# Field-pair products: two neighbouring samples on each partition, stores in 32 KB runs

## What was changed

A partition now holds two neighbouring samples. A load of A or B brings a pair of blocks, 2 MB, in runs of 16 KB, and there are two slots of such pairs. A product buffer holds four fields, 32 KB per partition, in four buffers rather than eight; VectorE still writes two fields with one instruction, and a store of 4 MB follows every second one. In a store the runs of neighbouring partitions lie 512 KB apart, since every other sample belongs to the other half of the pair. Loads of the next pair but one are issued after the 16 stores of a pair. The load of W is split in two parts by fields, in runs of 2 KB, and is staged in the last product buffer; the first samples of A and B are loaded apart from the second ones. The early store of a single field is gone.

```diff
-    IN_SLOTS = 2
+    PAIR = 2
+    PAIR_SLOTS = 2
+    IN_SLOTS = PAIR * PAIR_SLOTS
     TRIPS = BLOCKS // IN_SLOTS
...
-    OUT_SLOTS = 8
-    CHUNK = FIELDS * FE
+    OPS = GROUP // FIELDS
+    OUT_SLOTS = 4
+    ROUNDS = GROUPS // OUT_SLOTS
+    CHUNK = GROUP * FE
...
-    a_dram = A.rearrange("(n p) f e -> n p (f e)", p=P)
-    b_dram = B.rearrange("(n p) f e -> n p (f e)", p=P)
-    w_dram = W.rearrange("(g s) (h r) e -> (s h) g (r e)", s=GROUP, r=D_ROWS)
-    out_dram = out.rearrange("(n p) (c r) e -> n c p (r e)", p=P, c=CHUNKS)
+    a_dram = A.rearrange("(n p s) f e -> n p (s f e)", p=P, s=PAIR)
+    b_dram = B.rearrange("(n p s) f e -> n p (s f e)", p=P, s=PAIR)
+    w_dram = W.rearrange("(g s) (h r) e -> g (s h) (r e)", g=W_PARTS, r=W_RUN)
+    out_dram = out.rearrange("(n p s) (c r) e -> n s c p (r e)", p=P, s=PAIR, c=GROUPS)
...
-            def load_a(n, s):
+            def load_pair(n, s):
                 sp.dma_start(a_in[:, s, :], a_dram[n, :, :]).then_inc(a_loaded[s], 16)
-
-            def load_b(n, s):
                 sp.dma_start(b_in[:, s, :], b_dram[n, :, :]).then_inc(b_loaded[s], 16)
...
+            def trip(t, prefetch):
+                for s in range(PAIR_SLOTS):
+                    n = t * PAIR_SLOTS + s
+                    for h in range(PAIR):
+                        m = n * PAIR + h
+                        for c in range(GROUPS):
+                            sp.wait_ge(multiplied, (m * GROUPS + c + 1) * OPS)
+                            sp.dma_start(out_dram[n, h, c, :, :],
+                                         products[:, c % OUT_SLOTS, :]).then_inc(stored[c % OUT_SLOTS], 16)
                     if prefetch:
-
-                        sp.wait_ge(a_transposed, n * GROUPS + GROUPS)
-                        load_a(n + IN_SLOTS, s)
-                        load_b(n + IN_SLOTS, s)
+                        sp.wait_ge(a_transposed, (n + 1) * PAIR * GROUPS)
+                        load_pair(n + PAIR_SLOTS, s)
...
+            load_w(0)
+            sp.dma_start(a_in[:, 0, 0:FE], a_dram[0, :, 0:FE]).then_inc(a_first_loaded, 16)
+            load_w(1)
+            sp.dma_start(b_in[:, 0, 0:FE], b_dram[0, :, 0:FE]).then_inc(b_first_loaded, 16)
+            sp.dma_start(a_in[:, 0, FE:PAIR * FE], a_dram[0, :, FE:PAIR * FE]).then_inc(a_loaded[0], 16)
+            sp.dma_start(b_in[:, 0, FE:PAIR * FE], b_dram[0, :, FE:PAIR * FE]).then_inc(b_loaded[0], 16)
+            for n in range(1, PAIR_SLOTS):
+                load_pair(n, n)
...
+                    for g in range(GROUPS):
+                        slot = g % OUT_SLOTS
+                        dve.wait_ge(projected, n * GROUPS + g + 1)
+                        if first and g == OUT_SLOTS - 1:
+                            dve.wait_ge(w_transposed, W_PARTS * W_BANKS)
+                        if not (first and g < OUT_SLOTS):
+                            dve.wait_ge(stored[slot], 16 * (n * ROUNDS + g // OUT_SLOTS))
+                        for q in range(OPS):
+                            p_part = proj[g % PROJ_SLOTS][:, q * FIELDS * E:(q + 1) * FIELDS * E].rearrange(
+                                "p (r f e) -> p r f e", f=1, e=E).to_broadcast([P, FIELDS, F, E])
+                            o = products[:, slot, q * FIELDS * FE:(q + 1) * FIELDS * FE].rearrange(
+                                "p (r f e) -> p r f e", f=F, e=E)
+                            nc.vector.tensor_tensor(o, p_part, b_all, ALU.mult).then_inc(multiplied, 1)
```

More of the change, by code:

```diff
@@ L28, in bass_field_pair_products @@
     BLOCKS = BATCH // P
-    IN_SLOTS = 2
+    PAIR = 2
+    PAIR_SLOTS = 2
+    IN_SLOTS = PAIR * PAIR_SLOTS
     TRIPS = BLOCKS // IN_SLOTS
     BANK = 512
-    GROUP = BANK // P
+    GROUP = 4
     GROUPS = F // GROUP
     PROJ_SLOTS = 4
-    W_ROWS = P // GROUP
-    D_ROWS = E // W_ROWS
     FIELDS = 2
-    CHUNKS = F // FIELDS
-    GROUP_CHUNKS = GROUP // FIELDS
-    OUT_SLOTS = 8
-    CHUNK = FIELDS * FE
-    a_dram = A.rearrange("(n p) f e -> n p (f e)", p=P)
-    b_dram = B.rearrange("(n p) f e -> n p (f e)", p=P)
-    w_dram = W.rearrange("(g s) (h r) e -> (s h) g (r e)", s=GROUP, r=D_ROWS)
-    out_dram = out.rearrange("(n p) (c r) e -> n c p (r e)", p=P, c=CHUNKS)
+    OPS = GROUP // FIELDS
+    OUT_SLOTS = 4
+    ROUNDS = GROUPS // OUT_SLOTS
+    CHUNK = GROUP * FE
+    W_PARTS = 2
+    W_FIELDS = F // W_PARTS
+    W_BLOCKS = P // W_FIELDS
+    W_RUN = E // W_BLOCKS
+    W_PER_BANK = BANK // P
+    W_BANKS = W_RUN // W_PER_BANK
+    a_dram = A.rearrange("(n p s) f e -> n p (s f e)", p=P, s=PAIR)
+    b_dram = B.rearrange("(n p s) f e -> n p (s f e)", p=P, s=PAIR)
+    w_dram = W.rearrange("(g s) (h r) e -> g (s h) (r e)", g=W_PARTS, r=W_RUN)
+    out_dram = out.rearrange("(n p s) (c r) e -> n s c p (r e)", p=P, s=PAIR, c=GROUPS)
     with ExitStack() as ctx:
@@ L59, in bass_field_pair_products, with w_in @@
         ident = sb("ident", [P, P])
-        w_in = sb("w_in", [P, GROUPS, D_ROWS * E])
         w_t = sb("w_t", [E, F, E])
-        a_in = sb("a_in", [P, IN_SLOTS, FE])
-        b_in = sb("b_in", [P, IN_SLOTS, FE])
+        a_in = sb("a_in", [P, PAIR_SLOTS, PAIR * FE])
+        b_in = sb("b_in", [P, PAIR_SLOTS, PAIR * FE])
         a_t = sb("a_t", [E, 2, GROUP * P])
         products = sb("products", [P, OUT_SLOTS, CHUNK])
+        def w_in(g, r):
+            col = (g * W_RUN + r) * E
+            return products[:, OUT_SLOTS - 1, col:col + E]
         w_psum = [pb(f"w_psum{i}", [E, BANK]) for i in range(2)]
@@ L72, in bass_field_pair_products @@
         ident_ready = sem("ident_ready")
-        w_first_loaded = sem("w_first_loaded")
-        w_rest_loaded = sem("w_rest_loaded")
+        w_loaded = [sem(f"w_loaded{g}") for g in range(W_PARTS)]
+        a_loaded = [sem(f"a_loaded{s}") for s in range(PAIR_SLOTS)]
+        b_loaded = [sem(f"b_loaded{s}") for s in range(PAIR_SLOTS)]
         a_first_loaded = sem("a_first_loaded")
         b_first_loaded = sem("b_first_loaded")
-        a_loaded = [sem(f"a_loaded{s}") for s in range(IN_SLOTS)]
-        b_loaded = [sem(f"b_loaded{s}") for s in range(IN_SLOTS)]
         w_transposed = sem("w_transposed")
@@ L84, in bass_field_pair_products @@
         multiplied = sem("multiplied")
-        first_field_multiplied = sem("first_field_multiplied")
-        first_field_stored = sem("first_field_stored")
         stored = [sem(f"stored{s}") for s in range(OUT_SLOTS)]
@@ L100, in _, with load_w @@
         def _(sp):
-            def load_a(n, s):
+            def load_w(g):
+                col = g * W_RUN * E
+                sp.dma_start(products[:, OUT_SLOTS - 1, col:col + W_RUN * E],
+                             w_dram[g, :, :]).then_inc(w_loaded[g], 16)
+            def load_pair(n, s):
                 sp.dma_start(a_in[:, s, :], a_dram[n, :, :]).then_inc(a_loaded[s], 16)
-            def load_b(n, s):
                 sp.dma_start(b_in[:, s, :], b_dram[n, :, :]).then_inc(b_loaded[s], 16)
[L107 to L119, removed]
-                    if prefetch:
-                        sp.wait_ge(a_transposed, n * GROUPS + GROUPS)
-                        load_a(n + IN_SLOTS, s)
-                        load_b(n + IN_SLOTS, s)
@@ L128, in _ @@
[L128 to L138, removed]
+            def trip(t, prefetch):
[7 more added lines that the diff above has]
+                                         products[:, c % OUT_SLOTS, :]).then_inc(stored[c % OUT_SLOTS], 16)
+                    if prefetch:
+                        sp.wait_ge(a_transposed, (n + 1) * PAIR * GROUPS)
+                        load_pair(n + PAIR_SLOTS, s)
@@ L139, in _, with copy_w @@
+            trip(0, True)
             with sp.Fori(1, TRIPS - 1) as t:
-                trip(t, False, True)
-            trip(TRIPS - 1, False, False)
-            sp.wait_ge(first_field_stored, 16)
+                trip(t, True)
+            trip(TRIPS - 1, False)
             for s in range(OUT_SLOTS):
-                sp.wait_ge(stored[s], 16 * (BLOCKS * CHUNKS // OUT_SLOTS))
+                sp.wait_ge(stored[s], 16 * BLOCKS * ROUNDS)
         @block.scalar
         def _(act):
[L148 to L155, removed]
+            def copy_w(i):
+                g, j = i // W_BANKS, i % W_BANKS
+                r0 = j * W_PER_BANK
+                act.wait_ge(w_transposed, i + 1)
+                nc.scalar.copy(
+                    w_t[:, g * W_FIELDS:(g + 1) * W_FIELDS, :].rearrange(
+                        "e s (h r) -> e r s h", r=W_RUN)[:, r0:r0 + W_PER_BANK],
+                    w_psum[i % 2][:, :].rearrange("e (r s h) -> e r s h", r=W_PER_BANK, s=W_FIELDS),
+                ).then_inc(w_copied, 1)
@@ L156, in group, with copy_a @@
+            def copy_a(k, g, first):
                 act.wait_ge(a_transposed, k + 1)
@@ L163, in trip @@
                     for g in range(GROUPS):
-                        group((t * IN_SLOTS + s) * GROUPS + g, g, first_trip and s == 0)
+                        first = first_trip and s == 0
```

(55 more changed lines are left out.)

## The computation

```python
# A, B: (2048, 32, 64)   W: (32, 64, 64)
proj = jnp.einsum('bfe,fde->bfd', inputs_A, W)
B_, F_, E_ = inputs_A.shape
p = proj[:, :, None, :] * inputs_B[:, None, :, :]
return p.reshape(B_, F_ * F_, E_)
```

## The kernel as it stood

| What | Before |
|---|---|
| median of 3 runs | 1358.94 us (1358.54 to 1361.59) |
| span of the profiled execution | 1354.7 us |
| VectorE busy | 1129.5 us (83%) |
| TensorE matmul busy | 381.2 us (28%) |
| ScalarE busy | 78.5 us (6%) |
| DMA queue of loads and stores | 42960 packets, 570.97 MB, 99.6% |
| chain that ended last | DMA 77%, VectorE 17% |

### Profiler output for the unedited kernel

How to read it: one execution, slowest core, us unless ns; L and a number is a source line. 1 busy time by engine, 2 the same in 40 slices (tenths; PEclk the granted TensorE clock), 3 DMA queues, 4 the chain that set the end, 5 groups by cost and what they waited for, 6 DMA issues and landing times.

```text
span 1354.7 us, 5238 instructions
## 1 busy us (share of the span) xinstructions
PE 381.2 (28%) x1552; PEld 298.1 (22%) x1552; DVE 1129.5 (83%) x257; ACT 78.5 (6%) x137; POOL 0.7 (0%) x6
## 2 busy tenths in 40 slices
PE   6333322323223232232222322223222332223200
PEld 4222212212222122222222222222222222222200
DVE  7999979879798897988979789797897978979980
ACT  2100000000000000000000000000000000000000
POOL 0000000000000000000000000000000000000000
DMA  9999999999999999999999999999999999999996
GB/s 375 432 402 430 430 426 431 418 432 431 421 430 417 431 431 424 432 417 432 431 421 432 415 432 429 425 432 413 432 429 427 432 414 433 427 425 431 432 431 278
DMA packets 42968, 571.07 MB, mean 422 GB/s; under 512 B 4688, under 2 KB 5840, under 8 KB 6224
## 3 DMA queue, kind: packets, MB, share of 16 engines
q1 hardware_dynamic: 42960, 570.97, 99.6%
HBM read 34.08 MB, written 536.87 MB: 421 GB/s over the span
## 4 chain that ended last, share of the span: by engine, by line
DMA 77%; DVE 17%; issue 2%; PE 0%; SPq 0%; ACT 0%; DVEq 0%
DMA out_dram<-products 77%; DVE products L248 17%; DMA w_in<-in_L_rec_W_dram 0%; PE proj L201 0%; DVE products L246 0%; SPq L118 0%; PE t_psum L189 0%; PE w_psum L181 0%; ACT a_t L159 0%; SPq L129 0%; DVEq L233 0%; DVEq L236 0%
## 5 line engine op out<-in xcount | busy, mean ns | idle before, releaser
L248 DVE TENSOR_TENSOR products<-proj,b_in 128x4096 f32<-128x4096 f32 (+1 forms) x256 | 1127.3, 4415 | 180.3 <-DMA out_dram<-products 180.1
L201 PE MATMUL proj<-w_t,a_t 64*128 64x64 f32 x1024 | 250.7, 423 | 893.4 <-DVE products L248 889.0
L201 PEld LDWEIGHTS proj<-w_t,a_t 64*128 64x128 f32 x1024 | 227.6, 325 | 950.7 <-DVE products L248 758.4
L159 ACT COPY a_t<-t_psum 64x512 f32<-64x512 f32 x128 | 74.1, 579 | 1170.5 <-PE t_psum L189 1170.5
L189 PE MATMUL t_psum<-ident,a_in 128*64 128x128 f32 x512 | 135.7, 418 | 1.6 <-DMA a_in<-in_r_inputs_A_dram 1.6
L189 PEld LDWEIGHTS t_psum<-ident,a_in 128*64 128x64 f32 x512 | 69.0, 158 | 26.4 <-DMA a_in<-in_r_inputs_A_dram 2.0
L246 DVE TENSOR_TENSOR products<-proj,b_in 128x2048 f32<-128x2048 f32 x1 | 2.3, 2292 | 10.0 <-PE proj L201 10.0
L181 PE MATMUL w_psum<-ident,w_in 128*64 128x128 f32 x16 | 5.0, 417 | 6.8 <-DMA w_in<-in_L_rec_W_dram 6.8
L152 ACT COPY w_t<-w_psum 64x256 f32<-64x256 f32 x8 | 3.1, 384 | 25.1 <-PE w_psum L181 25.1
L181 PEld LDWEIGHTS w_psum<-ident,w_in 128*64 128x64 f32 x16 | 1.5, 142 | 7.6 <-issue 5.7
L152 ACT ACT_TABLE_LOAD x1 | 1.3, 1283 | 0.7 <-PEq L266 0.7
## 6 DMA issues: line engine op xcount, KB each, us to landing
out_dram<-products SPq DMA_DIRECT2D x255, 2048.0 KB, 34.6
a_in<-in_r_inputs_A_dram SPq DMA_DIRECT2D x15, 1024.0 KB, 36.9
b_in<-in_r_inputs_B_dram SPq DMA_DIRECT2D x15, 1024.0 KB, 39.1
out_dram<-products SPq DMA_DIRECT2D x2, 1024.0 KB, 8.3
b_in<-in_r_inputs_B_dram SPq DMA_DIRECT2D x2, 512.0 KB, 5.1
a_in<-in_r_inputs_A_dram SPq DMA_DIRECT2D x1, 896.0 KB, 10.0
w_in<-in_L_rec_W_dram SPq DMA_DIRECT2D x1, 448.0 KB, 8.3
a_in<-in_r_inputs_A_dram SPq DMA_DIRECT2D x1, 128.0 KB, 4.3
```

The source lines that it names most:

```text
L159: nc.scalar.copy(a_t[:, g % 2, :], t_psum[g % 2][:]).then_inc(a_copied, 1)
L201: last = nc.tensor.matmul(proj[g % PROJ_SLOTS][:, q * E:(q + 1) * E], a_t[:, g % 2, q * P:(q + 1) * P], w_t[:, g * GROUP + q, :], start=Tr ...
L248: nc.vector.tensor_tensor(o[:, r0:FIELDS], p_chunk[:, r0:FIELDS], b_all[:, r0:FIELDS], ALU.mult).then_inc(multiplied, 1)
```

## On the chip

Faster: a run takes 1.4% less time than it did.

The kernel after takes 1340.07 us (median of 4 runs, 1339.07 to 1340.79), the kernel before 1358.74 us beside it (1356.14 to 1361.59): ratio 0.9864, interval 0.9845 to 0.9882. That is 18.7 us less, where 9 were forecast. The profiled execution took 1339.82 us, with a span of 1338.0 us.

The account below looks back on a forecast made before the run. The prediction took the kernel to be bound by its transfers, with the queue always full. From 1358.9 us it took 8 us for cheaper loads and 1 us for longer stores, giving 1350 us, range 1336 to 1367.

Parts of the forecast that it names:

- Loads are priced by the packet, so half as many give back 8 us: Prefetched loads among the stores: 16 KB instead of 8 KB packets, half as many, give back about 8 us.
- The forecast's 16.5 us for all loads: Load slices of the page: about 15 GB/s less in 14 slices of 33.9 us costs 16.5 us in all.
- Stores at 432 GB/s are at a ceiling, so 32 KB runs give 1 us: Stores in 32 KB runs: engines look to be at a ceiling, so 0 to 4 us gained, likeliest 1.
- The opening is 0: Before the first store: 8.9 MB of loads queue instead of 4.7 MB, first product ready before they drain, so 0.
- The uneven end I leave as it is: End of the run: some 12 us of full rate lost to engines finishing unevenly, taken as unchanged.
- rows 512 KB apart spread worse over the memory, 1366 us: Store writes: rows 512 rather than 256 KB apart lose about 1.2%, some 15 us, giving 1366 us; slower given 0.25.
- The queue stayed full: Store queue: VectorE makes 4 MB in 8.8 us, the queue needs 9.7 us, so it stays full.
- VectorE stayed off the sum: VectorE's products: it waits for free buffers, so neither it nor TensorE enters the sum.

## Looking back

### Why the prediction was wrong in its sum

The forecast was 1350 us, 9 us faster, by 8 us from cheaper loads and 1 us from longer stores, with nothing for the opening and the uneven end. The kernel took 1340.1 us, 18.7 us faster than 1358.7. Direction and bound were right; the terms of the sum were not.

- **The main cause.** The kernel ends when the slowest of the 16 DMA engines ends, and the change takes time from that engine in two ways of about equal size. Stores in 32 KB runs and 4 MB transfers, with everything else of the change in place and the loads still one block at a time, brought 8.8 us (1348.7 to 1339.9 us). The remainder of the change without longer stores and without paired loads, that is the opening, the staging of W and the placing of neighbouring samples, brought 10.0 us (1358.7 to 1348.7 us). The loads in pairs brought nothing on top of that (1339.9 and 1340.1 us). The shares depend on the order: with the loads already in pairs, the longer stores brought 4.8 us (1344.9 to 1340.1 us).
- **Where the time went, by the completions of the two profiled runs.** The average engine was done 14.5 us earlier. Some 6.5 us of this are the pace of plain stores (9.69 us for 4 MB rather than twice 4.87), 6.8 us the steps with loads (10.1 us more than as many bytes of stores before, 3.3 us after), and the rest, about 1 us, includes the opening. The slowest engine was 8.4 rather than 10.9 us behind the average one, which makes 17.0 us between these two runs.
- **"Loads are priced by the packet, so half as many give back 8 us": this step failed.** With the loads broken into 8 KB runs again, in the same transfers, the kernel took 1339.6 us; with stores of 16 KB, loads after every pair of blocks took 1345.6 us in transfers of 1 MB with 8 KB runs and 1344.9 us in transfers of 2 MB with 16 KB runs. Stretches with loads are slower (411 to 424 GB/s with either run length), but not by the number of load packets. They did get cheaper, by nearly the 8 us that were forecast, and that is luck: there were twelve blocks of loads among the stores rather than fourteen, and 4 MB of loads cost the average engine 0.55 us among 32 KB stores, where it cost 1.27 us among 16 KB ones. Why longer stores make the loads between them cheaper is not shown. The forecast's 16.5 us for all loads was too much as well: it took the slices with loads at 413 to 418 GB/s, and they run from 402 to 427. With stores of 16 KB, issuing loads after every pair of blocks rather than every block was worth 3.2 to 3.9 us (1348.7 against 1345.6 and 1344.9); with stores of 32 KB it was worth nothing.
- **"Stores at 432 GB/s are at a ceiling, so 32 KB runs give 1 us": this step failed by its size.** They gave 4.8 to 8.8 us. Two packets of 16 KB still cost more than one of 32 KB. The same 32 KB took four packets of 309 ns (1236 ns), two of 611 (1222 ns) or one of 1213 ns. With 4 MB transfers throughout, the kernel took 1368.6, 1346.4 and 1340.1 us for runs of 8, 16 and 32 KB. It does not matter whether the two 16 KB packets lie apart in the output or follow each other (1346.4 and 1346.3 us). From 16 to 32 KB the average engine ended 12.2 us earlier (1339.3 to 1327.1 us from the first packet), but the engines also ended less evenly (10.7 us from the first to the slowest rather than 4.1), so only 6.3 us of it reached the time. A rate rounded to 432 could not show this: 9 ns in 1222 is 0.7%.
- **"The opening is 0": this step failed in part.** It was worth about 2 us: with the new opening and the old store and load sizes the first 10 us moved 316 rather than 247 GB/s, and at the end of the first block the slowest engine was 3.6 rather than 5.2 us behind the pace of plain stores. The prediction looked only at whether the queue would run dry. The new opening loads W in runs of 2 KB rather than 512 B, and it brings two more blocks of A and B ahead of the stores; which part of it brings the 2 us wasn't tried apart.
- **"The uneven end I leave as it is": this step failed.** It was seen, some 12 us of full rate, but taken as fixed. Before, the slowest engine ended 10.9 us after the average one; with stores and loads of the old sizes and rhythm but the new opening and row placing, 5.2 us. This difference of 5.7 us is the largest part of the 10.0 us that the opening and the placing brought together, and some 4.5 us of it arise where loads stand among the stores: before, the slowest engine loses 4.5 us on the average one in those steps, with the new opening and placing nothing in all; between stores alone it loses 4.2 and 4.1 us. Whether this comes from the placing of the samples, in the 16 KB stores or in the loads, or from the order in which the engines leave the opening wasn't tried apart and stays open.
- **The rival, "rows 512 KB apart spread worse over the memory, 1366 us", did not come about.** With 32 KB runs 256 KB apart the kernel took 1339.5 us, against 1339.6 with 512 KB. The Trainium skill, DMA: Bandwidth & Descriptors, section "Latency and other measured facts", has HBM copies with a row pitch of 512 KiB at 207 GB/s per direction where 214 is the full rate; these stores, which go from SBUF to HBM, show no such loss from 256 to 512 KB, and here the measurement decides.
- **What was right.** The queue stayed full, and VectorE stayed off the sum: it waited 177.6 us for stores, before 180.1.

The Trainium skill, DMA: Bandwidth & Descriptors, section "iDMA fabric — 4 AXI ports for 8 engines, asymmetric across TPBs", says that a bulk load runs at the pace of its slowest engine. The traces agree for stores: in the kernel before, ten of the engines had finished by 1338.6 us and the last at 1352.5.

### What to carry to other kernels

Where one queue bounds a kernel, take the bytes as given and look at three things: the packet price, which here still showed between 16 and 32 KB (6.3 us of 1346), the rate in the opening, and how unevenly the engines end. Here the uneven end was the sum of small delays along the whole run (15.2 us from the first engine to the slowest one block before the end, 15.1 us at the end), not a matter of the last transfer; so compare when the average engine and the slowest one finish before calling it fixed. Gains on one queue also don't add: pairing the loads was worth 3 to 4 us with stores in 16 KB runs and nothing with 32 KB.

### What the runs showed of the hardware that was not expected

- A longer run makes the average engine faster and the engines less alike: with 16 KB stores in 4 MB transfers the slowest engine ended 4.1 and 5.3 us after the first in two kernels, with 32 KB stores 10.1 to 11.1 us in four. In the kernel after, the step from one 4 MB store to the next without loads between them has a median of 9.76 us for the slowest engine and 9.69 us for the average.
- Loads of 4 MB between stores cost the average engine 1.27 us more than as many bytes of stores when these had 16 KB runs, and 0.55 us when they had 32 KB runs. The run length of the loads did not show.
- Stores of 16 KB runs were a little better in 2 MB transfers (1344.9 us) than in 4 MB ones (1346.4 us).
- In the profiled run with rows 256 KB apart the granted clock of TensorE was 0.51 of full speed, its level of 1.2 GHz, from the second slice on, after a first slice in which matmuls were busy for 6 tenths, as they also were in the kernel after, which kept 1.0. Of the four runs of the kernel with 8 KB loads, two at 0.51 took 1339.3 and 1339.4 us and two at 1.0 took 1339.8 and 1340.1. Where the queue is the bound, as here, the clock of TensorE does not show in the time.
